# Attention block: context rows transposed behind the eighth score group, and half of the out-projection inside the context

### What does this kernel compute?

```python
# x: (2, 512, 64, 64); xf: (2, 512, 4096), group-normalised; g_map: a global vector per channel, repeated
kv_in = concatenate([g_map, xf], axis=1)
q = proj(proj(xf, q_w1), q_w2)            # 256 x 4096; proj = 1x1 conv, affine, relu
k = proj(proj(kv_in, k_w1), k_w2)
v = proj(kv_in, v_w)
sim = einsum('bcn,bcm->bnm', q, k) * 256 ** -0.5
attn = softmax(sim, axis=-1)              # 4096 x 4096 for each image
ctx = einsum('bnm,bcm->bcn', attn, v)
x = x + proj(ctx, o_w)
```

### What does the change do?

TensorE transposes a context row behind the eighth score group of a tile instead of the fourth. The out-projection groups 0 and 1 move from ahead of the context to behind its second chunk. ScalarE casts the transposed row (`ct_hi`) at the start of the next step, ahead of the exponentials; it was behind the third cast of probabilities. Its reads of out-projection 0 and 1 move behind the exponentials. VectorE finishes the context row behind score copy 3 instead of 1, and makes `ct_lo` behind the row maximum instead of behind copy 5. The DMA queue issues the stores of the output rows 0 and 1, each with a load of residual rows, one or two places later.

```diff
@@ SyncE: turn_tile
                 store_turned(t, parity, 1)
-                outs(0)
                 store_turned(t, parity, 2)
                 load_turned(t, parity, 0)
-                outs(1)
+                outs(0)
                 store_turned(t, parity, 3)
                 load_turned(t, parity, 1)
+                outs(1)
                 load_turned(t, parity, 2)
@@ ScalarE: step
+                if not first:
+                    ct_high(t - 1, g * NC, i - 1)
                 for c in range(NCH):
                     exponential(t + 1, (i + 1) % 2, c)
...
                 pt_high(t + 1, 0)
                 ctx_part_out(t, i % 2)
-                pt_high(t + 1, 1)
-                pt_high(t + 1, 2)
-                ct_high(t, g * NC, i)
-                pt_high(t + 1, 3)
+                for c in range(1, NCH):
+                    pt_high(t + 1, c)
@@ ScalarE: step_project
-                exponential(t + 1, 1, 0)
+                ct_high(t - 1, (g - 1) * NC, TPB - 1)
+                for c in range(NCH):
+                    exponential(t + 1, 1, c)
+                q_high(0, g * (TPB // 2) + 1, t * NJ + NJ)
                 project_out(g - 1, 0)
-                exponential(t + 1, 1, 1)
                 project_out(g - 1, 1)
-                exponential(t + 1, 1, 2)
-                exponential(t + 1, 1, 3)
-                q_high(0, g * (TPB // 2) + 1, t * NJ + NJ)
...
-                ct_high(t, g * NC, 0)
                 pt_high(t + 1, 3)
@@ TensorE: next_scores
                     score(t + 1, (i + 1) % 2, j)
-                    if j == 3 and not first:
-                        if i > 0:
-                            turn_context(t - 1, g * NC, i - 1)
-                        else:
-                            turn_context(t - 1, (g - 1) * NC, TPB - 1)
+                if not first:
+                    if i > 0:
+                        turn_context(t - 1, g * NC, i - 1)
+                    else:
+                        turn_context(t - 1, (g - 1) * NC, TPB - 1)
@@ TensorE: step_project
                 next_scores(g, 0)
-                project_out(g - 1, 0)
-                project_out(g - 1, 1)
                 for c in range(NCH):
                     context(g * TPB, 0, c)
+                    if c == 1:
+                        project_out(g - 1, 0)
+                        project_out(g - 1, 1)
                 project_out(g - 1, 2)
                 project_out(g - 1, 3)
@@ VectorE: step
                     copy_scores(t + 1, j)
-                    if not first and j == 1:
+                    if not first and j == 3:
                         finish_context(t - 1, (i - 1) % 2)
-                    if not first and j == 5:
-                        ct_low(t - 1, (i - 1) % TPB)
                 row_max(t + 1, parity)
+                if not first:
+                    ct_low(t - 1, (i - 1) % TPB)
                 turn(t + 1)
```

More of the change, by code:

```diff
@@ L654, in project_out, with step @@
                     .then_inc(o_relu, 1)
-            def step(b, blk, i, last=False):
+            def step(b, blk, i, last=False, first=False):
                 g = b * NBLK + blk
                 t = g * TPB + i
+                if not first:
+                    ct_high(t - 1, g * NC, i - 1)
                 for c in range(NCH):
@@ L693, in last_step @@
                 t = g * TPB + TPB - 1
+                ct_high(t - 1, g * NC, TPB - 2)
                 if more_images:
@@ L743, in image @@
                     pt_high(b * NT, c)
-                step(b, 0, 0)
+                step(b, 0, 0, first=True)
                 with act.Fori(0, NBLK - 1) as blk:
```

### What does the profiler show before the change?

One profiled execution on the slowest core, in us unless ns is written; L12 is line 12 of the kernel. 1 busy time (PEld: TensorE's weight loads), 2 busy tenths in 40 slices (PEclk: granted clock), 3 DMA queues, 4 the chain that ended last, 5 costly groups with the idle time before them and its releaser, 6 DMA issues.

```text
span 2195.1 us, 31300 instructions
## 1 busy us (share of the span) xinstructions
PE 1960.4 (89%) x9656; PEld 1631.6 (74%) x9656; DVE 1162.2 (53%) x2244; ACT 878.0 (40%) x1282; POOL 887.9 (40%) x516
## 2 busy tenths in 40 slices
PE   0689989898989999999978999999999989998996
PEld 0478867787878777777756787777777878787875
DVE  5986655464545454545549665544444445444541
ACT  0563334344333334434346433433344334433342
POOL 0245533434343444443334462333434443434443
PEclk9989999999999999999989999999999999999998
DMA  6022256666766666666772232665656666576664
GB/s 218 20 76 69 61 146 198 196 192 191 216 185 198 195 193 193 185 205 202 209 237 106 77 91 79 178 197 175 205 168 198 186 186 190 177 203 182 189 188 125
DMA packets 358314, 366.98 MB, mean 167 GB/s; under 512 B 25600, under 2 KB 324864, under 8 KB 358272
## 3 DMA queue, kind: packets, MB, share of 16 engines
q1 hardware_dynamic: 358272, 366.46, 55.4%
HBM read 206.97 MB, written 159.38 MB: 167 GB/s over the span
## 4 chain that ended last, share of the span: by engine, by line
issue 45%; POOL 26%; PE 15%; DVE 4%; DMA 3%; SPq 3%; ACT 2%; POOLq 1%; DVEq 0%; ACTq 0%
POOL pt_lo L288 22%; PE ps L769 14%; POOL y_out L246 3%; DMA pt_raw<-probs_scratch 2%; SPq L420 2%; DVE probs L1098 1%; DVE bn_part L1302 1%; PE ps L836 1%; DVE x_blk L978 1%; SPq L355 1%; DVE max_part L1296 0%; ACT pt_hi L632 0%; DMA w_raw<-in_w_proj_dram 0%; POOL w_lo L282 0%; DVE e_img L1066 0%
## 5 line engine op out<-in xcount | busy, mean ns | idle before, releaser
L288 POOL TENSOR_TENSOR pt_lo<-pt_raw,pt_hi 128x1024 fp32r<-128x1024 f32 x256 | 611.4, 2389 | 987.2 <-ACT pt_hi L632 986.7
L836 PE MATMUL ps<-v_hl,pt_hi 128*128 128x512 f32 x2048 | 731.6, 401 | 19.6 <-POOL pt_lo L288 19.5
L632 ACT CAST pt_hi<-pt_raw 128x1024 fp32r<-128x1024 f32 x256 | 268.5, 1049 | 918.5 <-DMA pt_raw<-probs_scratch 914.1
L1087 DVE TENSOR_SCALAR_CACHE_REDUCE probs<-ps 128x512 f32<-128x512 f32 x512 | 345.7, 689 | 436.7 <-PE ps L769 429.3
L837 PE MATMUL ps<-v_hl,pt_lo 128*128 128x256 f32 x2048 | 576.9, 282 | 0.0
L836 PEld LDWEIGHTS ps<-v_hl,pt_hi 128*128 128x128 f32 x2048 | 387.1, 189 | 118.0 <-issue 13.8
L769 PE MATMUL ps<-k_hi,q_hi 128*128 128x512 f32 x1024 | 418.6, 409 | 16.3 <-DVE q_lo L1130 9.1
L1098 DVE STREAM_TRANSPOSE probs<-probs 128x1024 f32<-128x1024 f32 x256 | 318.9, 1246 | 201.8 <-ACT probs L625 184.6
L769 PE MATMUL ps<-k_lo,q_hi 128*128 128x512 f32 x1024 | 408.7, 399 | 0.0
L769 PE MATMUL ps<-k_hi,q_lo 128*128 128x512 f32 x1024 | 408.5, 399 | 0.0
L837 PEld LDWEIGHTS ps<-v_hl,pt_lo 128*128 128x128 f32 x2048 | 389.1, 190 | 2.4
(11 more groups left out here) (126 smaller groups left out, 2201.8 us busy)
## 6 DMA issues: line engine op xcount, KB each, us to landing
probs_scratch<-probs SPq DMA_DIRECT2D x256, 512.0 KB, 3.7
pt_raw<-probs_scratch SPq DMA_DIRECT2D x1024, 128.0 KB, 3.4
x_res<-in_x_dram SPq DMA_DIRECT2D x96, 256.0 KB, 3.5
x_img<-in_x_dram SPq DMA_DIRECT2D x16, 1024.0 KB, 12.4
out_dram<-y_out SPq DMA_DIRECT2D x64, 256.0 KB, 2.5
x_blk<-in_x_dram SPq DMA_DIRECT2D x28, 512.0 KB, 3.8
q_scratch<-lin SPq DMA_DIRECT2D x32, 256.0 KB, 2.0
q_raw<-q_scratch SPq DMA_DIRECT2D x64, 128.0 KB, 2.8
```

Of the source, the lines that this page charges most:

```text
L288: nc.gpsimd.tensor_tensor(pt_lo[:, c].rearrange("p m (a j) -> p m a j", a=NQ), pt_raw[:, c % 2].rearrange("p a m j -> p m a j"), pt_hi[:, ...
L632: nc.scalar.copy(pt_hi[:, c].rearrange("p m (a j) -> p m a j", a=NQ), pt_raw[:, c % 2].rearrange("p a m j -> p m a j")).then_inc(pt_hi_don ...
L836: nc.tensor.matmul(bank, pt_hi[:, c, k], v_hl[:, m], start=(m == 0), stop=False)
L1087: nc.vector.tensor_scalar(score_cols(j), ps[:, S_BANK + j % RING_S], SCALE, None, ALU.mult, ALU.max, accum_out=blk_max[:, j:j + 1]).then_i ...
```

### How long did it take before?

| | before |
|---|---|
| median of 3 runs | 2195.01 us |
| profiled execution, its own time | 2196.86 us |
| span of its trace | 2195.1 us |
| mean granted TensorE clock | 0.972 |
| TensorE matmul busy | 1960.4 us (89%) |
| VectorE busy | 1162.2 us (53%) |
| GpSimd busy | 887.9 us (40%) |
| ScalarE busy | 878.0 us (40%) |

### Did it help?

Change in run time: -2.4%.

The changed kernel takes 2142.75 us, the median of 4 runs (2142.15 to 2143.46), against 2194.57 us of the kernel before (4 runs): a ratio of 0.9756, 95% interval 0.9738 to 0.9774. It is 51.8 us faster. The profiled execution has a span of 2140.4 us, 54.7 us less than before, at a mean granted clock of 0.978.

A forecast was written before the change was run, and what follows sets the result against it. The prediction took TensorE's matmuls, plus gaps once per block of four query tiles, to set the time. About 94 us removed less up to 23 us returned gave 71 us: 2195 - 71, about 2125 us, range 2097 to 2160.

The forecast's parts named there:

- The transpose waits for the output rows, and four score groups more cover that wait: TensorE's transpose behind an out-projection: 47.0 us in 14 waits; moving it some 5.5 us later covers the 3.51 us gap.
- the other wait: First out-projection matmuls on TensorE wait for the low half of the context: 22.8 us in 16 waits, removed.
- The matmuls behind the gap run at a lower pace, and some 24 us come back with the gap: TensorE behind the long gap: about seven matmuls at 0.63 instead of 0.39 us, in 14 places, 24 us.
- Removed: 94 us, all of it on TensorE's path: On TensorE, the sum of 47.0 us, 22.8 us and 24 us comes off the time, about 94 us.
- A cast ahead of the exponentials goes into that ring and gives up to 23 us back: On ScalarE, the context's cast, about 0.37 us, lengthens the loop of exponentials in some 62 tiles: up to 23 us lost.
- The ring could take over and the kernel end slower, at about 2215 us: Residual store and load delay the fourth probabilities store, holding the ring 7 us in 14 steps: about 2215 us; slower, chance 0.05.

### Why was the prediction right in direction and too large in size?

The main cause of the outcome: in each of 14 steps with an out-projection two waits on TensorE held up one another's remedy, and the change removes both at once. That step fell from 31.44 to 26.19 us between the exponentials of successive tiles, 14 x 5.25 = 73.5 us; the other steps gave 21 us back, and the kernel went from 2194.57 to 2142.75 us. The gain ends at a second loop, called the ring here: exponentials on ScalarE, transposes on VectorE, a store and a load of the probabilities by DMA, casts on ScalarE, and the next tile's exponentials. Before the change ScalarE came to the exponentials of these 14 steps and waited 61.7 us in all, 4.4 us each, for row maxima of scores that TensorE had still to make. After it this wait is gone, and the ring sets the pace. In these steps the ring itself became about 1 us shorter too: from ScalarE's timelines, the last cast starts 24.98 us behind the first exponential, on average, instead of 25.99 us.

- *The transpose waits for the output rows, and four score groups more cover that wait.* Right: 47.0 us before, 0.5 us after. But the prediction added it to the other wait as if each could be had alone, and neither can. With the transpose moved alone the kernel took 2209.2 us: the low half of the context is now made behind a cast that ScalarE reaches only once the probabilities are back, and TensorE waits for it 88.2 us in 16 waits, up to 6.5 us each. With the projection moved alone it took 2195.01 us: TensorE reaches the transpose earlier and waits there 69.3 us. With both, two chunks of context cover the time until the low half is there, and 9.9 us of that wait remain.
- *The matmuls behind the gap run at a lower pace, and some 24 us come back with the gap.* Right in kind and nearly in size: TensorE was busy 18.9 us less with the same matmuls. The prediction took the lower pace to follow every one of the 14 gaps; in the trace before, it followed 11 of them, and behind the other three the matmuls ran at full pace. From one 512-column matmul to the next it is 0.43 us at the lower pace (536.32 to 536.75 us in the trace before) and 0.23 us at the higher (531.12 to 531.35 us). The Trainium skill's page "TensorE: Matmul & The Clock Gate" (Part 1) gives 426.7 ns in a cold array and 215.7 ns in a warm one; this trace agrees with the first and lies some 6% above the second.
- *Removed: 94 us, all of it on TensorE's path.* This is the step that made the forecast too large. It sums TensorE's waits as though TensorE went on setting the time. The removal itself came about, 100.8 us with 22.5 us of a wait for the finished context row that the prediction had left out. But the steps with an out-projection gave 73.5 us, because there the ring became the limit, at 26.19 us. What lay beyond that on TensorE was no longer worth anything: 44.1 us of new waits opened there.
- *A cast ahead of the exponentials goes into that ring and gives up to 23 us back.* Right in kind; that 21 us came back is in part luck. With the cast put behind the exponentials in three steps of four, the kernel took 2131.63 us, 11 us less, or about 15 us if all 62 tiles are taken alike, an estimate from these 46. Some 6 us of the 11 lay in the steps with an out-projection, so that of the 21 us given back elsewhere the cast explains only a part. The largest part, 11.1 us, lies in the 7 steps behind an out-projection in the first image, which went from 24.05 to 25.64 us and stayed at 25.79 us with the cast moved. There rows of the next image are loaded; with the step before them shorter, the DMA queue issues these loads behind the start of the exponentials and ahead of the probabilities, whose first load then comes 7.02 us behind the first exponential instead of 5.89 us. In the second image, where there are no such loads, these steps grew by 0.29 us only, and with the transpose moved alone, where the step before still took 31.60 us, they took 24.46 us in the first image too. No run left the loads out.
- *The ring could take over and the kernel end slower, at about 2215 us.* It did take over, without making the kernel slower. The prediction feared that the output rows' stores, each with a load of residual rows, would now hold up the fourth store of probabilities. That was misread: before the change two such pairs stood ahead of this store, after it one. The sum behind the 2215 us of this case does not come out of its terms either (2195 - 94 + 23 + 14 x 7 = 2222 us). Why the steps with an out-projection still take 26.19 us, 1.80 us more than the 34 others, was not tried. With one of six matmuls of each score group left out, TensorE was busy 79.1 us less and the kernel took 2139.54 us, an interval that overlaps that of the full kernel. A ring that sets the time is also why ScalarE's reads of the out-projection had to move from between the exponentials: with those alone put back, the step took 28.14 us and the kernel 2170.0 us. And TensorE has to keep up with the ring: with the projection alone put back ahead of the context on TensorE, TensorE came last again, ScalarE's cast waited 5.81 us for its transpose, and the kernel took 2208.9 us.

So 94 - 23 = 71 us was forecast and 51.8 us measured, inside the range and about three quarters of the size. The Trainium skill's page "Perfetto Trace Analysis" (Optimization Strategy) advises to find the gaps on the engine that one optimizes for and to let what they wait for start sooner. The traces agree as far as TensorE set the time, and show where that ends: 81.9 us of gaps closed, 44.1 us of new ones opened.

### What carries over to other kernels?

Gaps on the busiest engine are worth at most the distance to the next loop: before adding them up, read how much earlier the second loop could turn. Here that stood in the trace before, in ScalarE's wait of 4.58 us between the last cast and the exponentials, 61.7 us in the 14 steps, against the 94 us that were added up on TensorE. Where an operand is made later, move its consumer in the same change, on every engine that touches it: each half of this one alone made the kernel no more than 0.25% faster, or slower. And an instruction of 0.36 us on an engine that is 40% busy cost 11 us in some 46 tiles, 0.24 us in each, because it stood between a DMA's arrival and the start of the next round.

### What did the runs show of the hardware?

Gaps of the same length, for the same wait, did not have the same effect on TensorE's clock. Two matmuls of the kernel before with the gap ahead of each, and the stretches behind them, TensorE alone (start and end, length, busy time and instructions, granted clock, DMA share, GB/s):

```profile
1056.11 0.41 PE L847 MATMUL ps<-ident,ctx_row 128*128 128x128 f32 x2 [3.34 <-ACT y_out L652]
...
1905.64 0.66 PE L847 MATMUL ps<-ident,ctx_row 128*128 128x128 f32 x2 [3.35 <-ACT y_out L652]
```

```profile
1056.10:1059.50 3.40, 3.40 (x16) 1.00 0.46 134
1905.60:1909.00 3.40, 3.36 (x9) 0.50 0.44 128
```

And of the kernel after:

```profile
569.13 0.49 PE L768 MATMUL ps<-k_hi,q_hi 128*128 128x512 f32 x1 [1.90 <-DVE q_lo L1130]
...
669.38 0.49 PE L768 MATMUL ps<-k_hi,q_hi 128*128 128x512 f32 x1 [1.89 <-DVE q_lo L1130]
```

```profile
669.40:672.70 3.30, 3.30 (x15) 1.00 0.87 246
...
569.70:573.00 3.30, 3.30 (x10) 0.52 0.98 254
```

Before, a gap of 3.34 us was followed by a granted clock of 1.00, the 2.4 GHz level, and one of 3.35 us by 0.50, the 1.2 GHz level. After the change a gap of 1.89 us was followed by 1.00, and one of 1.90 us by 0.52, nearly all of it the 1.2 GHz level. So the length of a gap did not decide alone, and making a gap shorter may still leave the slower pace behind it. What else sets the gaps of each pair apart was not tried.
